# Two gated layers on one Trainium2 core: the layer 0 attention slot in a new order on four engines

## The chip, the cores and the metric

The kernel runs on one core of a Trainium2 chip. The metric is the device time of one execution in microseconds (us); lower is better. The core's engines are TensorE (PE in the profile, its weight loads PEld), VectorE (DVE), ScalarE (ACT), GpSimd (POOL) and SyncE (SP), which here only starts DMAs. Each engine runs its own instruction stream in order; they meet at semaphores.

## The reference

The input is 4 batches of 1024 tokens with 128 features. Two layers follow each other. A layer normalises its input, runs an attention branch and a feed-forward branch on it, and adds attention times silu(feed-forward) to the input. The change lies in the attention of layer 0:

```python
# h: the normalised input after a gated depthwise convolution of width 3
# 16 heads of size 64; keys and values have 4 heads, each used by 4 query heads
kc = k.reshape(B, NH, C, SPLIT, HD)                  # keys in C = 16 chunks of SPLIT = 64
scores = jnp.einsum('bhqd,bhckd->bhcqk', q, kc) * HD ** (-0.5)
w = jax.nn.softmax(scores, axis=-1)                  # softmax inside each chunk
chunk_out = jnp.einsum('bhcqk,bhckd->bhcqd', w, vc)
sum_w = w.sum(axis=-1, keepdims=True)
out = (chunk_out * sum_w).sum(axis=2) / (sum_w.sum(axis=2) + 1e-09)
return out.transpose(0, 2, 1, 3).reshape(B, S, NH * HD) @ w_o.T
```

Every query attends to all 1024 keys, but the softmax has its own maximum and its own sum in each of 16 chunks of 64 keys. Layer 0's feed-forward part picks one of 8 experts for a batch; layer 1 has causal attention with 8 heads and a mixture of 16 experts.

## The kernel before, in words

Layer 0 attention runs as 128 slots. A slot h is one head of one batch with 512 of its queries (4 x 16 x 2 = 128); two neighbouring slots (an even one and the odd one behind it) are a pair, which shares the projection of its queries and its output. The order of a slot is written out by hand, once for each of four engines, in loops `for h in range(...)` whose bodies call small functions. Since work on one head reaches over several slots, a loop body mixes steps of several heads. The steps, by engine:

- TensorE. `scores(h, t)` (L1138, L1139): queries by keys for 128 queries into PSUM banks 0 and 1, two matmuls on 64 rows each, which run side by side; needed only for the maxima. `turn_maxima` (L1149) transposes the maxima. `turned_scores(h, u)` (L1161, L1162): unit u of 8, keys by queries, two fp16 matmuls, with the maxima subtracted in the second; banks 2 and 3 in turn. `sum_chunks` (L1174): sums of the exponentials by chunk, four matmuls on 32 columns each. `spread_inverse` (L1184): spreads the inverses over the rows into bank 5. `products(k, u)` (L1196), called by `quarter(h, q)`: one PV unit of pair k, for both heads, two fp32 matmuls on 64 columns each, accumulated in bank 4 over u = 0 to 7. An even slot has units 5, 6 and 7 of an older pair and unit 0 of the next; an odd slot has units 1 to 4. `project_output` (L1213), `queries` (L1124) and `project_shared` (L1108 for keys, L1113 for values) come in some slots; the last two and the transposed maxima and chunk sums share bank 7.
- ScalarE. `exps(h, u)` (L539): exponential of one turned unit into SBUF. `max_rows` (L530) copies the transposed maxima, `q_leading` (L519, L520) makes the fp16 queries, `whole_queries` (L509, L510) takes projected queries out of bank 7, `copy_shared` (L549 to L557) keys or values, `output` (L564) a pair's result.
- VectorE. `maxima(h, t)` (L792): chunk maxima of one score tile. `invert` (L800): inverse of the sums. `normalize(h, i)` (L806): two units of exponentials times the inverse. `keys_rest` (L784): the low part of new keys, which waits for `copy_shared`. `convolve` (L768, L773) prepares the next batch in slots 13 to 15 of 32, `add_gated` (L813, L816) closes half a batch in slot 3 and 19 of 32.
- GpSimd. `sum_units(h, u)` (L409): adds up the eight units of exponentials, seven adds in a row; `q_rest` (L397): the low part of the queries; `permute` (L388) once a batch.

Waits that bind the order: a turned unit waits for the exponential two units before it (bank reuse); `scores(h, t + 1)` waits for `maxima(h, t)`; `turn_maxima` in slot h waits for the maxima of slot h + 1's head and for bank 7, so for `whole_queries` and `keys_rest` of the slots before; `sum_chunks(h - 1)` waits for the last add of slot h - 1 and for `max_rows(h + 1)`; `spread_inverse` waits for `invert` and for the last normalisation of the head before. Shared keys and values come in twelve odd slots of 32:

```python
SHARED = {1: ("key", 2, 1), 3: ("value", 1, 0), 5: ("key", 3, 0), 7: ("key", 3, 1), 9: ("value", 2, 0),
          11: ("value", 3, 0), 21: ("key", 0, 0), 23: ("key", 0, 1), 25: ("key", 1, 0), 27: ("key", 1, 1),
          29: ("value", 0, 0), 31: ("key", 2, 0)}
```

Those from slot 21 on are for the next batch. Keys with a 1 at the end (the far half) need one more copy on ScalarE.

## Time and profile before

| | |
|---|---|
| median of 3 runs | 3056.15 us (3048.91 to 3057.75) |
| the profiled execution | 3056.32 us, span 3054.5 us |
| TensorE busy | 2800.0 us, 92% of the span |
| VectorE busy | 2228.9 us, 73% |
| ScalarE busy | 1801.6 us, 59% |
| GpSimd busy | 1339.6 us, 44% |
| first and last turned score unit start | 168.5 us and 1797.7 us |

Busy shares are means over a span that holds several stages; the attention of layer 0 takes the stretch between the two times of the last row, and the rest is weights, normalisation and experts ahead of it and layer 1 behind it. A matmul's duration in the records includes its way through the array, so that starts of neighbouring matmuls stand closer than one lasts.

### The profile page before, as it was taken

What the parts mean: (1) busy time and instruction counts of PE and PEld (TensorE: products, weight loads), DVE (VectorE), ACT (ScalarE), POOL (GpSimd) and SP (SyncE); (2) the same over time, 40 slices, a digit from 0 to 9 for tenths busy, and PEclk for the clock granted to TensorE, in tenths of its full rate; (3) what the DMA queues carried; (4) which work ended last, traced back from release to release, by engine and by line L of the source; (5) the groups of instructions that cost most, each with busy time, mean ns of one, the idle gap of its engine ahead of it and who ended that gap; (6) DMA issues with size and microseconds to landing.
All of it is one profiled execution on the core that took longest, in us unless ns stands there. A gap on an engine that the chain in (4) does not pass through costs nothing.

```text
span 3054.5 us, 52922 instructions
## 1 busy us (share of the span) xinstructions
PE 2800.0 (92%) x17488; PEld 1433.7 (47%) x17488; DVE 2228.9 (73%) x3234; ACT 1801.6 (59%) x3510; POOL 1339.6 (44%) x1186
## 2 busy tenths in 40 slices
PE   5879999999999999999999976999979989899898
PEld 3523333333333333333333334777747746667567
DVE  5068887888878888878888865888857557466475
ACT  4356566666566665666666634888855445445454
POOL 1067787777877777877778850000010000000000
PEclk9889999999999999999999985999989999999899
DMA  3000000000000000000000001000000000000000
GB/s 87 1 1 1 1 1 1 1 1 1 1 1 1 1 1 1 1 1 1 1 1 1 1 8 55 1 0 0 0 1 1 1 7 0 7 0 0 7 0 7
DMA packets 25276, 15.42 MB, mean 5 GB/s; under 512 B 7821, under 2 KB 23201, under 8 KB 25121
## 3 DMA queue, kind: packets, MB, share of 16 engines
q1 hardware_dynamic: 25120, 13.43, 1.7%
q8 instruction: 88, 1.44, 0.2%
q14 instruction: 68, 0.55, 0.1%
HBM read 11.33 MB, written 2.10 MB: 4 GB/s over the span
## 4 chain that ended last, share of the span: by engine, by line
PE 77%; DVE 15%; issue 5%; ACT 2%; POOL 0%; DVEq 0%; POOLq 0%; ACTq 0%
PE ps L1196 13%; PE ps L1161 8%; PE ps L1426 7%; PE ps L1162 6%; PE ps L1138 4%; PE ps L1184 4%; DVE big L806 4%; PE ps L1358 3%; DVE negm L792 3%; DVE negm L957 2%; PE ps L1367 2%; PE ps L1213 2%; PE ps L1320 2%; PE ps L1322 2%; PE ps L1321 2%
## 5 line engine op out<-in xcount | busy, mean ns | idle before, releaser
L409 POOL TENSOR_TENSOR att_t<-att_t,big 128x512 f32<-128x512 f32 x768 | 983.7, 1281 | 132.2 <-ACT big L539 62.5
L539 ACT ACTIVATE big<-ps 128x512 f32<-128x512 f32 x1024 | 596.6, 596 | 529.8 <-PE ps L1162 523.1
L792 DVE TENSOR_REDUCE negm<-ps 128x16 f32<-128x1024 f32 x512 | 623.2, 1217 | 141.5 <-PE ps L1139 135.1
L806 DVE TENSOR_TENSOR big<-big,ps 128x1024 f32<-128x1024 f32 x512 | 613.7, 1200 | 27.8 <-PE ps L1184 27.0
L1196 PE MATMUL ps<-big 128*64 128x512 f32 x2048 | 556.3, 623 | 0.7 <-ACT big L564 0.7
L1161 PE MATMUL ps<-qhi,kst 128*128 128x512 f16 x1024 | 398.5, 389 | 0.1
L1162 PE MATMUL ps<-q,kst 128*128 128x512 f16 x1024 | 390.6, 381 | 0.0
L654 ACT ACTIVATE big<-ps 128x512 f32<-128x512 f32 (+3 forms) x384 | 168.1, 489 | 250.9 <-PE ps L1397 188.6
L1426 PEld LDWEIGHTS ps<-vbd,big 128*128 128x128 f32 x2304 | 285.3, 193 | 41.6 <-issue 29.0
L436 POOL COPY wq_dup<-wt 128x64 f32 (+1 forms) x32 | 7.6, 236 | 676.8 <-PE ps L1358 676.7
L1426 PE MATMUL ps<-vbd,big 128*128 (+1 forms) x2304 | 295.9, 275 | 0.0
L1161 PEld LDWEIGHTS ps<-qhi,kst 128*128 128x128 f16 x1024 | 98.8, 96 | 359.4 <-issue 219.6
L409 POOL TENSOR_TENSOR att_t<-big 128x512 f32<-128x512 f32 x128 | 165.2, 1291 | 218.9 <-ACT big L539 218.1
L1138 PE MATMUL ps<-kst,qhi 64*128 64x512 f16 x512 | 200.9, 392 | 57.8 <-DVE negm L792 56.0
L957 DVE TENSOR_REDUCE negm<-ps 128x1 f32<-128x128 f32 (+7 forms) x256 | 191.8, 749 | 45.5 <-PE ps L1370 42.9
L1138 PEld LDWEIGHTS ps<-kst,qhi 64*128 64x128 f16 x512 | 47.4, 93 | 362.2 <-issue 265.2
L1139 PE MATMUL ps<-big,qhi 64*128 64x512 f16 x512 | 201.3, 393 | 0.0
L397 POOL TENSOR_TENSOR q<-big,qhi 64x512 f16<-64x512 f32 x128 | 147.2, 1150 | 111.1 <-ACT qhi L520 111.1
L427 POOL MEMSET kst<- 64x2048 f16 x1 | 2.3, 2283 | 423.1 <-DVE big L917 423.1
L1196 PEld LDWEIGHTS ps<-big 128*64 128x64 f32 x2048 | 102.6, 135 | 172.3 <-issue 169.1
L800 DVE RECIPROCAL zinv<-ps 128x128 f32<-128x128 f32 x128 | 122.2, 955 | 79.8 <-PE ps L1174 75.2
L1320 PE MATMUL ps<-vbd,big 128*128 128x128 f16 x1024 | 178.1, 219 | 1.2 <-DVE big L901 1.1
(211 smaller groups left out, 5077.6 us busy)
## 6 DMA issues: line engine op xcount, KB each, us to landing
x_sb<-in_L_attn_hidden_states SPq DMA_DIRECT2D x4, 512.0 KB, 6.2
big<-in_L_ffn_W SPq DMA_DIRECT2D x8, 256.0 KB
big<-in_L_ffn_w SPq DMA_DIRECT2D x1, 2048.0 KB, 8.3
out_x<-x_sb SPq DMA_DIRECT2D x4, 512.0 KB, 3.2
big<-in_L_attn_Wqkv SPq DMA_DIRECT2D x1, 768.0 KB, 7.6
big<-in_L_attn_w_q SPq DMA_DIRECT2D x1, 512.0 KB, 7.3
big<-in_L_attn_w_o SPq DMA_DIRECT2D x1, 512.0 KB, 5.4
vcur<-in_positions SPq DMA_DIRECT2D x2, 256.0 KB, 3.9
```

Of the source, the lines that this page charges most:

```text
L409: last = nc.gpsimd.tensor_tensor(w, e[:, 0] if u == 1 else w, e[:, u], ALU.add)
L539: nc.scalar.activation(weights_of(h)[:, u, :], ps[:, 2 + u % 2, :], ACT.Exp).then_inc(e_ready, 1)
L792: nc.vector.tensor_reduce(negm[h % 2][:, t, 0:16], s_ps.rearrange("p (u c r) -> p c u r", u=U, c=NCH), mybir.AxisListType.XY, ALU.max, neg ...
L806: nc.vector.tensor_tensor(e, e, ps[:, 5, :].unsqueeze(1).to_broadcast([P, 2, BANK]), ALU.mult).then_inc(p_ready, 1)
L957: nc.vector.tensor_reduce(negm1[:, t % HALF, :], s_ps[:, 0:(t + 1) * P], AX, ALU.max, negate=True).then_inc(s1_max, 1)
L1138: nc.tensor.matmul(ps[:, 0, :], qhi[i][0:D, tile], kst[0:D, g, 0:BANK], start=True, stop=True)
L1139: nc.tensor.matmul(ps[:, 1, :], qhi[i][D:P, tile], far_keys[D:P, g, :], start=True, stop=True).then_inc(s_psum, 1)
L1161: nc.tensor.matmul(dst, kst[:, g, u * P:(u + 1) * P], qhi[i][:, cols], start=True, stop=False)
L1162: nc.tensor.matmul(dst, kst2[:, g, u * P:(u + 1) * P], q2[i][:, cols], start=False, stop=True).then_inc(st_psum, 1)
L1196: last = nc.tensor.matmul(ps[m * D:(m + 1) * D, 4, :], V[:, g, u, :], weights_of(2 * k + m)[:, u, :], start=(u == 0), stop=(u == U - 1))
L1320: nc.tensor.matmul(dst, hi, w_hi, start=(f == 0), stop=False)
L1426: last = nc.tensor.matmul(ps[:, 4 + t % 2, 0:D + 1], big1[:, half, blk, bass.ds(t % HALF * P, P)], v1[:, bass.ds(h, 1), blk, :].rearrange( ...
```

## The change

Only the order of calls changes, on four engines, in layer 0's slots. `sum_units` and `exps` take one unit in place of a range. TensorE issues the first two turned units together, three PV units directly behind the first score tile, the fourth at the slot's end; each of the other score tiles moves behind two turned units or beside PV; `project_shared` and `project_output` move behind the fourth score tile. ScalarE does `max_rows` and `q_leading` ahead of all exponentials of the slot, `copy_shared` behind exponential 5 and `whole_queries` behind exponential 7. VectorE does both late normalisations in a row and `keys_rest`, `add_gated` and `convolve` at the end of the slot. GpSimd does `q_rest` first.

```diff
--- before.py
+++ after.py
@@ -397,25 +397,29 @@
                 nc.gpsimd.tensor_tensor(q2[i][0:D, cols], q_whole[0:D, h % 2], qhi[i][0:D, cols],
                                         ALU.subtract).then_inc(q_ready, 1)
 
-            def sum_units(h, units):
+            def sum_units(h, u):
 
                 e, w = weights_of(h), sums[h % 2]
-                for u in units:
-                    if u == 1 and h >= 2:
-                        pool.wait_ge(z_psum, h - 1)
-                    pool.wait_ge(e_ready, h * U + u + 1)
-                    if u > 1:
-                        pool.wait_ge(sum_step, h * (U - 2) + u - 1)
-                    last = nc.gpsimd.tensor_tensor(w, e[:, 0] if u == 1 else w, e[:, u], ALU.add)
-                    last.then_inc(sum_step if u < U - 1 else sum_ready, 1)
+                if u == 1 and h >= 2:
+                    pool.wait_ge(z_psum, h - 1)
+                pool.wait_ge(e_ready, h * U + u + 1)
+                if u > 1:
+                    pool.wait_ge(sum_step, h * (U - 2) + u - 1)
+                last = nc.gpsimd.tensor_tensor(w, e[:, 0] if u == 1 else w, e[:, u], ALU.add)
+                last.then_inc(sum_step if u < U - 1 else sum_ready, 1)
+
             permute(0)
             for h in range(-4, SLOTS):
-                if h >= 0:
-                    sum_units(h, range(1, 3))
                 if 0 <= h + 3 < SLOTS:
                     q_rest(h + 3)
                 if h >= 0:
-                    sum_units(h, range(3, U))
+                    sum_units(h, 1)
+                    sum_units(h, 2)
+                    sum_units(h, 3)
+                    sum_units(h, 4)
+                    sum_units(h, 5)
+                    sum_units(h, 6)
+                    sum_units(h, 7)
                 if h % (2 * NH) == NH + 2 and h // (2 * NH) + 1 < B and h > 0:
                     permute(h // (2 * NH) + 1)
 
@@ -530,13 +534,12 @@
                     last = nc.scalar.mul(q2[i][MROWS, c0:c0 + P], turned[32 * t:32 * t + 32, :], 0.5)
                 last.then_inc(mt_ready, 1)
 
-            def exps(h, units):
-
-                for u in units:
-                    act.wait_ge(st_psum, h * U + u + 1)
-                    if h >= 4:
-                        act.wait_ge(pv_psum, (h // 2 - 2) * U + u + 1)
-                    nc.scalar.activation(weights_of(h)[:, u, :], ps[:, 2 + u % 2, :], ACT.Exp).then_inc(e_ready, 1)
+            def exps(h, u):
+
+                act.wait_ge(st_psum, h * U + u + 1)
+                if h >= 4:
+                    act.wait_ge(pv_psum, (h // 2 - 2) * U + u + 1)
+                nc.scalar.activation(weights_of(h)[:, u, :], ps[:, 2 + u % 2, :], ACT.Exp).then_inc(e_ready, 1)
 
             def copy_shared(h):
 
@@ -565,26 +568,26 @@
 
             for h in range(-11, SLOTS + 4):
                 here = 0 <= h < SLOTS
-                if here:
-                    exps(h, range(0, 1))
                 if 0 <= h + 1 < SLOTS:
                     max_rows(h + 1)
-                if here:
-                    exps(h, range(1, 2))
                 if 0 <= h + 3 < SLOTS:
                     q_leading(h + 3)
                 if here:
-                    exps(h, range(2, 6))
+                    exps(h, 0)
+                    exps(h, 1)
+                    exps(h, 2)
+                    exps(h, 3)
+                    exps(h, 4)
+                    exps(h, 5)
+                if shared_of(h) is not None:
+                    copy_shared(h)
                 if h % 2 == 0 and pair_left(h) is not None:
                     output(pair_left(h))
                 if here:
-                    exps(h, range(6, 7))
+                    exps(h, 6)
+                    exps(h, 7)
                 if pair_asked(h) is not None:
                     whole_queries(pair_asked(h))
-                if shared_of(h) is not None:
-                    copy_shared(h)
-                if here:
-                    exps(h, range(7, 8))
 
 
             norm_act(1)
@@ -824,26 +827,25 @@
                     maxima(h + 2, 0)
                 if later:
                     normalize(h - 2, 2)
+                    normalize(h - 2, 3)
                 if more:
                     maxima(h + 2, 1)
                 if late:
                     invert(h - 1)
-                if later:
-                    normalize(h - 2, 3)
                 if more:
                     maxima(h + 2, 2)
+                if late:
+                    normalize(h - 1, 0)
+                if more:
+                    maxima(h + 2, 3)
+                if late:
+                    normalize(h - 1, 1)
+                if shared_of(h) is not None:
+                    keys_rest(h)
                 if h % 2 and pair_left(h) is not None and pair_left(h) % (NH // 2) == NH // 2 - 1:
                     add_gated(pair_left(h) // (NH // 2))
                 if 0 < h < SLOTS - 2 * NH and h % (2 * NH) in range(NH - 3, NH):
                     convolve(h // (2 * NH) + 1, h % (2 * NH) - NH + 3)
-                if late:
-                    normalize(h - 1, 0)
-                if more:
-                    maxima(h + 2, 3)
-                if shared_of(h) is not None:
-                    keys_rest(h)
-                if late:
-                    normalize(h - 1, 1)
 
 
             dve.wait_ge(x_ready, B * 2)
@@ -1224,42 +1226,39 @@
                 here, more, late = 0 <= h < SLOTS, 0 <= h + 2 < SLOTS, 0 <= h - 1 < SLOTS
                 if here:
                     turned_scores(h, 0)
+                    turned_scores(h, 1)
                 if 0 <= h + 1 < SLOTS:
                     turn_maxima(h + 1)
-                quarter(h, 0)
                 if more:
                     scores(h + 2, 1)
-                if here:
-                    turned_scores(h, 1)
-                if h % 2 and pair_left(h) is not None:
-                    project_output(pair_left(h))
-                if here:
-                    turned_scores(h, 2)
+                quarter(h, 0)
+                quarter(h, 1)
+                quarter(h, 2)
                 if late:
                     sum_chunks(h - 1)
-                quarter(h, 1)
                 if more:
                     scores(h + 2, 2)
                 if here:
+                    turned_scores(h, 2)
                     turned_scores(h, 3)
-                    turned_scores(h, 4)
                 if late:
                     spread_inverse(h - 1)
+                if here:
+                    turned_scores(h, 4)
+                    turned_scores(h, 5)
                 if more:
                     scores(h + 2, 3)
-                if here:
-                    turned_scores(h, 5)
-                quarter(h, 2)
+                if shared_of(h) is not None:
+                    project_shared(h)
+                if h % 2 and pair_left(h) is not None:
+                    project_output(pair_left(h))
+                if pair_asked(h) is not None:
+                    queries(h)
                 if here:
                     turned_scores(h, 6)
-                if pair_asked(h) is not None:
-                    queries(h)
-                if shared_of(h) is not None:
-                    project_shared(h)
+                    turned_scores(h, 7)
                 if 0 <= h + 3 < SLOTS:
                     scores(h + 3, 0)
-                if here:
-                    turned_scores(h, 7)
                 quarter(h, 3)
```

## Rows read from the trace of the kernel before

**Rows 1.** Windows view: stretch; us; PE, PEld, DVE, ACT, POOL busy; clock, DMA.

```profile
156.90:1797.70 1640.80, 1568.71 (x8142) 570.75 (x8143) 1340.63 (x1194) 1027.07 (x2060) 1282.94 (x1023) 0.99 0.00 1
```

**Rows 2.** Timeline of TensorE, slots 56 to 58: start us, us, engine, line, operation.

```profile
888.91 0.39 PE L1161 MATMUL ps<-qhi,kst 128*128 128x512 f16 x1
...
902.57 0.39 PE L1161 MATMUL ps<-qhi,kst 128*128 128x512 f16 x1
...
903.01 0.27 PE L1149 MATMUL ps<-ident,negm 128*128 128x128 f32 x1
903.22 1.08 PE L1196 MATMUL ps<-big 128*64 128x512 f32 x4
...
906.41 0.42 PE L1174 MATMUL ps<-att_t,chunk_rows 128*32 128x128 f32 x8
906.76 1.08 PE L1196 MATMUL ps<-big 128*64 128x512 f32 x4
...
908.54 0.38 PE L1161 MATMUL ps<-qhi,kst 128*128 128x512 f16 x1
...
909.09 1.13 PE L1184 MATMUL ps<-zinv,row_chunks 128*128 128x128 f32 x8
910.15 0.39 PE L1138 MATMUL ps<-kst,qhi 64*128 64x512 f16 x1
...
912.46 1.02 PE L1108 MATMUL ps<-vcur,wk_dup 128*128 128x512 f32 x2
913.41 0.39 PE L1138 MATMUL ps<-kst,qhi 64*128 64x512 f16 x1
...
913.73 0.39 PE L1161 MATMUL ps<-qhi,kst 128*128 128x512 f16 x1
...
914.27 1.08 PE L1196 MATMUL ps<-big 128*64 128x512 f32 x4
915.28 0.39 PE L1161 MATMUL ps<-qhi,kst 128*128 128x512 f16 x1
...
917.75 0.39 PE L1138 MATMUL ps<-kst,qhi 64*128 64x512 f16 x1 [0.74 <-DVE negm L792]
...
928.24 0.39 PE L1161 MATMUL ps<-qhi,kst 128*128 128x512 f16 x1
```

**Rows 3.** Timeline of TensorE in the start and the drain of the stage.

```profile
165.38 0.60 PE L1138 MATMUL ps<-kst,qhi 64*128 64x512 f16 x1 [1.33 <-DVE negm L792]
...
165.92 2.07 PE L1108 MATMUL ps<-vcur,wk_dup 128*128 128x512 f32 x2
167.92 0.60 PE L1138 MATMUL ps<-kst,qhi 64*128 64x512 f16 x1
...
168.46 0.50 PE L1161 MATMUL ps<-qhi,kst 128*128 128x512 f16 x1
...
1814.40 5.37 PE L1196 MATMUL ps<-big 128*64 128x512 f32 x24
```

**Rows 4.** Timeline of ScalarE, VectorE and GpSimd in slot 57.

```profile
903.83 1.10 ACT L530 ACTIVATE q<-ps 32x128 f16<-32x128 f32 x4
...
906.90 0.96 DVE L800 RECIPROCAL zinv<-ps 128x128 f32<-128x128 f32 x1 [1.02 <-PE ps L1174]
...
909.96 6.92 POOL L409 TENSOR_TENSOR att_t<-att_t,big 128x512 f32<-128x512 f32 x5
...
910.25 1.22 DVE L806 TENSOR_TENSOR big<-big,ps 128x1024 f32<-128x1024 f32 x1 [0.19 <-PE ps L1184]
...
914.61 0.69 DVE L784 TENSOR_TENSOR kst<-ps,kst 64x512 f16<-64x512 f32 x1 [2.00 <-ACT kst L552]
...
915.92 0.60 ACT L539 ACTIVATE big<-ps 128x512 f32<-128x512 f32 x1 [0.85 <-PE ps L1162]
```

**Rows 5.** Timeline of VectorE and GpSimd at a convolve step.

```profile
766.51 1.27 POOL L409 TENSOR_TENSOR att_t<-att_t,big 128x512 f32<-128x512 f32 x1 [0.40 <-ACT big L539]
...
767.98 3.23 DVE L773 SCALAR_TENSOR_TENSOR hcur<-xnt,conv_wg,hcur 128x1024 f32<-128x1024 f32 x1
768.85 6.30 POOL L409 TENSOR_TENSOR att_t<-att_t,big 128x512 f32<-128x512 f32 x4
```

## Prediction, on record before the change was run

> **What bounds the kernel now.** I read the page first, for the share of each engine and the granted clock; then one row that covers layer 0 attention (the windows view); then the timeline of TensorE through one slot; then the same microseconds on the other engines. The attention stage lasts 1640.8 us of the 3054.5 us span. In it TensorE is busy 1568.7 us (96%), VectorE 1340.6, GpSimd 1282.9 and ScalarE 1027.1, at a mean granted clock of 0.99, that is 2.4 GHz nearly throughout [rows 1]. All 128 slots lie in it, 12.8 us each. Divided by 128 the others have 10.5, 10.0 and 8.0 us of work in a slot. So TensorE sets the pace, and VectorE and GpSimd stand close behind it.
>
> The reader should look at the start times of the matmuls, not at their durations: starts stand closer together than one lasts. Slot 57 runs from 902.57 to 915.28, 12.71 us, with no idle TensorE anywhere [rows 2]. Its cost has two parts. One is streaming: a turned score unit (two fp16 matmuls, full array) costs 0.44, a PV unit about 0.86. The other is a toll each time the tile shape changes between 128x128, 64-row (scores), 64-column (PV) and 32-column (chunk sums). A PV unit followed by another kind costs 1.01 (914.27 to 915.28), while six PV units in a row last 5.37 us: less the last one's 1.08, that is 0.86 a unit [rows 3]. A turned unit ahead of PV costs 0.54 (913.73 to 914.27) in place of 0.44. A score pair ahead of a turned unit costs 0.32 (913.41 to 913.73) [rows 2]. A seam thus costs 0.10 to 0.15. The transposition of the maxima is the exception: 0.21 before PV, no toll to be seen.
>
> A second cost stands in some even slots. Slot 58 lasts 12.96 (915.28 to 928.24) and slot 56 lasts 13.66 (888.91 to 902.57), where the steps of an even slot sum to 11.82 (worked out below; slot 57 has the output projection on top). The stall is at 917.75: the score pair waits for the maxima on VectorE [rows 2]. Its cause is one slot back. keys_rest (0.69 us) stands ahead of a normalisation in VectorE's order and waited 2.00 us for ScalarE's copies of the key bank [rows 4]; all of VectorE's order queued behind it, the next slot's maxima too.
>
> **The change, part by part.** No instruction is added or removed, and no DMA is touched. All of it is order.
>
> *TensorE's seams.* From the code, an even slot before: ts0, tm, PV, S, ts1, ts2, chunks, PV, S, ts3, ts4, spread, S, ts5, PV, ts6, queries, S, ts7, PV: fifteen changes of shape, counting the one into the next slot. After: ts0, ts1, tm, S, PV, PV, PV, chunks, S, ts2, ts3, spread, ts4, ts5, S, queries, ts6, ts7, S, PV: ten. With the steps from the rows the old order sums to 0.44+0.21+1.01+0.32+0.44+0.54+0.35+1.01+0.32+0.44+0.55+1.06+0.32+0.54+1.01+0.44+0.95+0.32+0.54+1.01 = 11.82 (turned unit to chunks is taken as to PV, queries as the key projection, 0.95). The new one: 0.44+0.44+0.21+0.32+0.86+0.86+1.01+0.35+0.32+0.44+0.55+0.96+0.44+0.54+0.32+0.86+0.44+0.54+0.32+1.01 = 11.23. Some steps stand in no row of before: tm to scores (I take 0.24, a little over the 0.21 to PV), PV to chunks (1.01, as to any other kind), chunks to scores (0.35, as to PV), scores to PV and to queries (0.32, as to ts; in the start, where a score matmul lasts 0.60 in place of 0.39, scores to a key projection costs 0.54, 165.38 to 165.92, and scores to ts 0.54 as well, 167.92 to 168.46) [rows 3], spread to ts (1.06 less a seam). That gives 11.26; I take 0.55 us less. Bounds: a toll that doesn't shrink leaves 0; if all five seams are of the dear kind (0.15) it is 0.75. I take 0.55, and the same in odd slots, whose projections only move. Leaving out the first and last four slots, where TensorE waits for others, 120 x 0.55 = 66 us.
>
> *The keys.* keys_rest now stands behind the slot's last normalisation. Does it still wait? New key projection: starts at 8.06 in the slot. In the trace the copies' end, so keys_rest, comes 2.15 after the projection's start (912.46 to 914.61) [rows 2, 4], 0.6 more for a far key: 10.2 to 10.8. VectorE is free at about 10.5 (below). So the wait of 2.00 shrinks to 0.3 at most, and nothing but the next maxima stands behind it. Half the key slots cost 1.14 and half 1.85 in the slot after (12.96 and 13.66 less 11.82). There are 26 of them past the start: 5, 7, 21, 23, 25, 27, 31, eight in each of the next two batches, three in the last. 26 x 1.5 = 39 us. Bounds 0 and 39.
>
> *What is late next.* Each engine's new slot, in us from TensorE's ts0, with the trace's lags: a turned unit reaches ScalarE 0.64 after its start (915.28 to 915.92), chunks reach VectorE after 0.49, spread after 1.16 [rows 2, 4].
> ScalarE: tm at 0.88, the four max_rows copies (1.10) end at 2.3, two query copies (taken as an exponential, 0.60) at 3.5, exps 0 and 1 at 4.1 and 4.7. TensorE wants exp 0 at 4.8 (ts2): 0.7 spare. In even slots exp 7 ends at 10.7 and whole_queries at 11.9, 0.65 into the next slot, where tm waits for it at 0.88: 0.2 spare, the tightest place.
> GpSimd: q_rest from 3.6, the first add at 4.75, the second when exp 2 is there at 6.2, five more at 1.41 from start to start (five take 6.92, one 1.27) [rows 4, 5], done at 14.5, that is 3.3 in the next slot. TensorE wants it at 4.14 (chunks): 0.8 spare. As a loop: chunks, ts2, exp 2, six adds, next chunks: 10.5 against 11.26.
> VectorE: chunks at 4.14, reciprocal 4.65 to 5.6; spread at 5.8 doesn't wait; normalise at 7.0, maxima 3 at 8.2, normalise to 10.5, then maxima 0 of the next, done at 0.5 in the next slot. TensorE wants them at 1.1: 0.6 spare. It idles 1.0 before the reciprocal.
> So PV's units find their normalised weights a slot old, and no steady wait is left.
>
> *Convolve and add_gated* also move behind the last normalisation; each delays maxima 0 as it did. Taken at no gain and no loss, within 3 us. One convolve step took 3.23 us while four adds beside it took 6.30, so 1.67 from start to start against 1.41 elsewhere [rows 4, 5]; the new place lies beside the adds too. By the Trainium skill (GPSIMD Engine Reference, Specifications) GpSimd's SBUF interfaces are shared with VectorE, with contention where VectorE reads two SBUF inputs; the trace agrees, and no other large VectorE instruction of a slot has two.
>
> The sum: 3054.5 less 66 less 39 is 2949.5 us of span. The profiled execution took 1.8 us more than its span and stands at the median of the runs. So 2951 us.
>
> **The rivals.**
> *Dearer seams.* A score pair is short (0.32 with its toll), and fp32 weights must be in place behind them: twice before PV and once before queries or a projection. If these loads are laid bare, 0.05 to 0.2 each, 0.3 a slot, then 120 x 0.3 = 36 us go back: 2987. Against it: the 0.54 into a key projection, whose weights are fp32 too, is no more than the 0.54 into ts [rows 3]. The Trainium skill (TensorE: Matmul & The Clock Gate, Step-by-step: what each phase is for) lets a weight load run ahead only where row groups don't conflict or the background buffer is free, and 64-row scores ahead of full rows might conflict. By that rule the time would be this rival's; no row of before shows it at the full clock.
> *The transposition waits for whole_queries.* Spare is 0.2. If ScalarE ends 0.5 later, every second slot waits 0.3: 62 x 0.3 = 19, 2970.
> *VectorE eats the gain.* If its stretch from chunks to maxima 0 is 1.4 longer than I reckon, the 0.6 spare is gone and 0.8 a slot is lost, all of the 105 us: 3056, no change. Nothing in the rows is that long.
> *Slower: GpSimd stretches.* With VectorE denser, adds at the 1.67 seen beside the convolve would make 7 x 1.67 + 1.1 = 12.8 us a slot, more than the mean of now with convolve and start in it; at 1.71 it is 13.1, and 128 x 0.3 = 38 us are lost: 3094. It decides from 1.67 an add on. Against it: adds take 1.41 now, beside a VectorE that is busy 82% of the stage [rows 1, 4].
> *Better than reckoned.* Seams of 0.15: 120 x 0.2 = 24 less, 2927.
>
> **How the numbers follow.** Forecast 0.62 (2935 to 2965). Dearer seams 0.17. Transposition 0.10. Better 0.05. No change 0.03. Slower 0.03. Range 2928 to 2993: it takes in the first three cases and leaves out 0.1 to 0.2. A difference of 0.3% (9 us) is about what this measurement can tell. Faster 0.94, same 0.03, slower 0.03.
>
> **What would show it.** Slot starts 11.26 apart in even slots (11.8 before), 12.1 in odd slots with a key, and no 12.96 or 13.66; PV units 0.86 apart inside the three; scores to PV 0.32; the wait of L1138's scores on maxima in convolve and add_gated slots alone; keys_rest waiting under 0.5. I am wrong if steady slots show an idle TensorE ahead of tm, chunks or S, or if scores to PV costs over 0.45.

## The result, and the profile after

The changed kernel takes 2913.94 us (median of 4 runs, 2911.27 to 2916.08) against 3056.2 us before: a ratio of 0.9539, 95% interval 0.952 to 0.9557, so 4.6% faster. The record said 2951, with a range from 2928 to 2993: the direction was right, and the gain, 142 us, was a third larger than the 105 of the record and outside the range.

The profiled execution's span fell from 3054.5 to 2910.1 us, by 144.4. From the first to the last turned score unit it was 1629.2 us (168.5 to 1797.7) and is now 1487.2 (169.15 to 1656.37): 142.0 of the 144.4 come from inside the slots.

The windows view of layer 0 attention after the change answers to [rows 1]; columns are the stretch, its length, busy us of PE, PEld, DVE, ACT and POOL, the granted clock and the DMA figures:

```profile
157.60:1656.40 1498.80, 1478.09 (x8143) 614.14 (x8144) 1327.82 (x1194) 992.81 (x2060) 1294.06 (x1022) 0.99 0.00 1
```

TensorE is busy 98.6% of a stretch that is 142 us shorter, VectorE 89%, GpSimd 86%. The last two do what they did, in less time.

The timeline of TensorE after, slot 57 (a key slot, 838.41 to 850.46) and slot 58 (an even slot, 850.46 to 861.61), answers to [rows 2]:

```profile
838.41 0.39 PE L1163 MATMUL ps<-qhi,kst 128*128 128x512 f16 x1
...
839.49 0.39 PE L1140 MATMUL ps<-kst,qhi 64*128 64x512 f16 x1
...
850.46 0.39 PE L1163 MATMUL ps<-qhi,kst 128*128 128x512 f16 x1
...
851.33 0.27 PE L1151 MATMUL ps<-ident,negm 128*128 128x128 f32 x1
851.53 0.39 PE L1140 MATMUL ps<-kst,qhi 64*128 64x512 f16 x1
...
851.85 2.80 PE L1198 MATMUL ps<-big 128*64 128x512 f32 x12
854.58 0.43 PE L1176 MATMUL ps<-att_t,chunk_rows 128*32 128x128 f32 x8
854.94 0.39 PE L1140 MATMUL ps<-kst,qhi 64*128 64x512 f16 x1
...
855.26 0.39 PE L1163 MATMUL ps<-qhi,kst 128*128 128x512 f16 x1
...
855.70 0.38 PE L1163 MATMUL ps<-qhi,kst 128*128 128x512 f16 x1
...
856.13 1.11 PE L1186 MATMUL ps<-zinv,row_chunks 128*128 128x128 f32 x8
857.08 0.38 PE L1163 MATMUL ps<-qhi,kst 128*128 128x512 f16 x1
...
858.36 1.13 PE L1126 MATMUL ps<-hcur_odd,wt 128*128 128x512 f32 x2
859.32 0.38 PE L1163 MATMUL ps<-qhi,kst 128*128 128x512 f16 x1
...
861.61 0.39 PE L1163 MATMUL ps<-qhi,kst 128*128 128x512 f16 x1
```

Three things are to be seen. The key slot lasts 12.05 (12.71 before) and the slot behind it 11.15 (12.96 or 13.66 before): no key slot leaves a stall. Scores ahead of PV cost 0.32 (851.53 to 851.85), as taken, and three PV units up to the chunk sums 2.73, as 0.86 + 0.86 + 1.01 had it. An even slot of the record was 11.26, and it is 11.16. And the step from a turned unit to the spread of the inverses is 0.43 (855.70 to 856.13), where [rows 2] have 0.55 (908.54 to 909.09). The record carried that 0.55 over as a price. The experiments show that 0.12 of it was a wait.

VectorE's timeline after, in the key slot, answers to [rows 4]:

```profile
843.02 0.96 DVE L803 RECIPROCAL zinv<-ps 128x128 f32<-128x128 f32 x1 [0.88 <-PE ps L1176]
...
847.57 1.21 DVE L809 TENSOR_TENSOR big<-big,ps 128x1024 f32<-128x1024 f32 x1
848.81 0.69 DVE L787 TENSOR_TENSOR kst<-ps,kst 64x512 f16<-64x512 f32 x1
849.56 1.22 DVE L795 TENSOR_REDUCE negm<-ps 128x16 f32<-128x1024 f32 x1
```

keys_rest does not wait here (2.00 before), and VectorE idles 0.88 ahead of the inverse (0.78 in slot 58), where the record had 1.0. But the inverse has no time to spare on its other side. VectorE's row in slot 58 and that of TensorE's weight loads:

```profile
855.07 0.96 DVE L803 RECIPROCAL zinv<-ps 128x128 f32<-128x128 f32 x1 [0.78 <-PE ps L1176]
```

```profile
856.08 0.97 PEld L1186 LDWEIGHTS ps<-zinv,row_chunks 128*128 128x128 f32 x8 [0.28 <-DVE zinv L803]
```

The inverse ends at 856.03, and the first weights of its spread load at 856.08, right behind it. The record let the spread wait for nothing; c_split below shows that it loses about 0.06 in an even slot.

Where the 142.0 us come from, worked out from the starts of the slots, classed by the code's slot numbers:

| | slots | gain each | gain | on record |
|---|---|---|---|---|
| every slot's own length | 120 | 0.66 | 79 | 66 |
| stall behind key slots | 26 | 1.49 | 39 | 39 |
| slots 13 to 16 of three batches (convolve), beyond their 0.66 | 12 | 1.64 | 20 | 0 |
| slots around add_gated, beyond their 0.66 | 15 | 0.22 | 3 | 0 |
| odd slots without shared projection, beyond their 0.66 | 10 | 0.20 | 2 | 0 |
| first four, last three | 7 | -0.1 | -1 | 0 |

### The profile page after: what moved, and what is told of

The parts are those of the page before. It is cut to its first block, busy times and chain, and to the rows that moved or that the text cites. A ratio compares the mean times of both kernels' runs of the same rounds, so it can differ in the third digit from the quotient of the medians.

```text
span 2910.1 us, 52922 instructions
## 1 busy us (share of the span) xinstructions
PE 2705.9 (93%) x17488; PEld 1476.3 (51%) x17488; DVE 2215.9 (76%) x3234; ACT 1768.1 (61%) x3510; POOL 1352.5 (46%) x1186
## 4 chain that ended last, share of the span: by engine, by line
PE 85%; DVE 10%; issue 2%; ACT 2%; POOL 1%; DVEq 0%; POOLq 0%; ACTq 0%
PE ps L1198 16%; PE ps L1163 8%; PE ps L1425 7%; PE ps L1164 7%; PE ps L1140 5%; PE ps L1186 4%; PE ps L1357 4%; DVE negm L959 2%; PE ps L1126 2%; PE ps L1366 2%; PE ps L1319 2%; PE ps L1321 2%; PE ps L1320 2%; PE ps L1391 2%; PE ps L1305 2%
## 5 line engine op out<-in xcount | busy, mean ns | idle before, releaser
L542 ACT ACTIVATE big<-ps 128x512 f32<-128x512 f32 x1024 | 556.3, 594 | 294.5 <-PE ps L1164 291.4
L1198 PE MATMUL ps<-big 128*64 128x512 f32 x2048 | 496.8, 606 | 1.4 <-DVE big L809 1.4
L534 ACT ACTIVATE q<-ps 32x128 f16<-32x128 f32 x512 | 137.0, 268 | 155.6 <-PE ps L1151 151.1
L1198 PEld LDWEIGHTS ps<-big 128*64 128x64 f32 x2048 | 125.0, 136 | 208.4 <-issue 175.0
L903 DVE TENSOR_TENSOR big<-big 128x1024 f16<-128x1024 f32 x128 | 155.8, 1217 | 30.3 <-ACT big L624 30.3
```

Of the source, the lines that this page charges most:

```text
L542: nc.scalar.activation(weights_of(h)[:, u, :], ps[:, 2 + u % 2, :], ACT.Exp).then_inc(e_ready, 1)
L1198: last = nc.tensor.matmul(ps[m * D:(m + 1) * D, 4, :], V[:, g, u, :], weights_of(2 * k + m)[:, u, :], start=(u == 0), stop=(u == U - 1))
```

## The experiments

The twelve kernels, with the span of each profiled execution as its difference to 3054.5 us, and the stretch from the first to the last turned unit as its difference to 1629.2 us. The a's and b's put parts of the change into the kernel before; the c's and d alter the changed kernel.

| kernel | span | slots |
|---|---|---|
| a_norm | -19 | -15 |
| a_keys | -27 | -29 |
| a_conv | -20 | -20 |
| a_dve | -74 | -62 |
| b_pe | +139 | +140 |
| b_pe_norm | +5 | +2 |
| b_pe_dve | -87 | -86 |
| c_act | -90 | -92 |
| c_pool | -118 | -119 |
| c_split | -107 | -109 |
| c_norm | +2 | +2 |
| d_four | -78 | -78 |
| the changed kernel | -144 | -142 |

Only the slots' order was edited, so the second column is the better measure. In a_dve the two differ by 12 us, gained outside the slots; that execution was granted a mean clock of 0.971, the three other runs of a_dve 0.964 to 0.966.

**a_norm: one normalisation ahead of the inverse.**

```diff
+                if later:
+                    normalize(h - 2, 3)
                 if late:
                     invert(h - 1)
-                if later:
-                    normalize(h - 2, 3)
```

> The kernel before with one edit on VectorE: the fourth normalisation of head h - 2 stands ahead of the inverse, not behind it. Theory 1 (the step from a turned unit to the spread of the inverses, 0.55 before and 0.43 after, held a wait of 0.11 on that normalisation in every slot, which I took for part of a seam): the step falls to 0.43 and the time by about 120 x 0.11 = 13 us, to 3043. Theory 2 (the 0.11 is the toll of 0.10 for loading fp32 weights behind turned units, and the new order hides it some other way): no change, 3056, and the step stays 0.55.

Measured: 3037.53 us, ratio 0.9947 (0.9931 to 0.9964). The timeline of TensorE:

```profile
970.14 0.38 PE L1161 MATMUL ps<-qhi,kst 128*128 128x512 f16 x1
...
970.57 1.05 PE L1184 MATMUL ps<-zinv,row_chunks 128*128 128x128 f32 x8
971.56 0.39 PE L1138 MATMUL ps<-kst,qhi 64*128 64x512 f16 x1
```

The step is 0.43, and the spread itself takes 0.99 to the scores where [rows 2] have 1.06. An even slot falls from 11.82 to 11.63: 0.19 of it was a wait on VectorE. The old order had inverse, then normalisation, and the spread needs both. The trace of before shows it when one looks for it. VectorE's normalisation behind the inverse and TensorE's weight load for the spread:

```profile
907.78 1.16 DVE L806 TENSOR_TENSOR big<-big,ps 128x1024 f32<-128x1024 f32 x1
```

```profile
909.05 0.97 PEld L1184 LDWEIGHTS ps<-zinv,row_chunks 128*128 128x128 f32 x8 [0.41 <-issue]
```

The normalisation ends at 908.94, and the weights load at 909.05. No idle time stands in TensorE's row of matmuls, because the record of the matmul before it lasts longer than its start-to-start distance. Theory 1 holds, with 0.19 in place of 0.11. The slots behind key slots (12.95 and 13.66) and the four at a convolve, taken together, gain nothing here, so that all slots together gain 15 us and not 120 x 0.19 = 23.

The rest of an even slot's gain, 11.63 to 11.16, is 0.47, for five changes of tile shape less. Step by step, from the starts of an even slot in both traces, it isn't 0.09 five times: 0.31 come from PV (two exits from it less, at 0.15 each), 0.13 from the turned units, 0.04 from the spread.

**a_keys: keys_rest behind the last normalisation.**

```diff
+                if late:
+                    normalize(h - 1, 1)
                 if shared_of(h) is not None:
                     keys_rest(h)
-                if late:
-                    normalize(h - 1, 1)
```

> The kernel before with one edit on VectorE: keys_rest stands behind the slot's last normalisation. Theory 1 (the whole loss in slots behind a key slot comes from VectorE's queue standing behind keys_rest): 26 x 1.5 = 39 us less, 3017. Theory 2 (the new order of TensorE and ScalarE is needed as well, since the old one asks for the key bank's copies late, behind exponential 6): half of it at most, 3036 or more.

Measured: 3027.23 us, ratio 0.9915 (0.9899 to 0.9932). Slots behind key slots last 11.95 and 12.66, where they lasted 12.96 and 13.66: each gains 1.0, 26 us in all, and 0.13 or 0.84 of stall stays. So in the old order of the other engines, the place on VectorE gives two thirds of the 1.49 that the whole change gives. Neither theory had it: it lies between them. Which engine holds the rest is for c_act.

**a_conv: add_gated and convolve at VectorE's slot end.**

```diff
-                if h % 2 and pair_left(h) is not None and pair_left(h) % (NH // 2) == NH // 2 - 1:
-                    add_gated(pair_left(h) // (NH // 2))
-                if 0 < h < SLOTS - 2 * NH and h % (2 * NH) in range(NH - 3, NH):
-                    convolve(h // (2 * NH) + 1, h % (2 * NH) - NH + 3)
...
                 if late:
                     normalize(h - 1, 1)
+                if h % 2 and pair_left(h) is not None and pair_left(h) % (NH // 2) == NH // 2 - 1:
+                    add_gated(pair_left(h) // (NH // 2))
+                if 0 < h < SLOTS - 2 * NH and h % (2 * NH) in range(NH - 3, NH):
+                    convolve(h // (2 * NH) + 1, h % (2 * NH) - NH + 3)
```

> The kernel before with one edit on VectorE: add_gated and convolve stand behind the slot's last normalisation. Theory 1 (place alone: in the new place nothing but the next maxima waits, and convolve's long durations come from meeting GpSimd's adds at a bad moment and stay as they fall): about 15 to 23 us less, 3033 to 3041. Theory 2 (what was on record: each delays the maxima as before): within 3 us of 3056. The durations of the nine convolve steps in the stage show whether a step can last 1.28 beside adds: 1.28 or 2.3 to 3.2.

Measured: 3036.0 us, ratio 0.9943 (0.9927 to 0.996). Theory 1: the gain lies in its 15 to 23. Slots 45 to 48 last 12.05, 11.82, 12.35, 12.20 where they lasted 13.48, 14.03, 14.03, 11.82. At the old place the convolve stood ahead of a normalisation, the fourth maxima and the second normalisation; at the new one only the next slot's first maxima are behind it, and VectorE's idle time ahead of the inverse takes up most of the delay. Its durations changed as well, which the section on the hardware takes up: the three convolve steps of slots 45 to 47 took 7.35 us in all and now take 4.84. That is 2.5 of the 4.9 us that the four slots gain, so their duration is half of the gain at most, and the rest is place. add_gated gains little in the new place: slot 51 goes from 13.50 to 12.05, but slot 52 from 11.82 to 13.08.

**a_dve: the whole new VectorE order alone** (the three edits together).

> The kernel before with the whole new VectorE order and the old order on the other three engines. Theory 1 (the three VectorE effects add up, and the seams are TensorE's alone): 13 + 39 + 20 = 72 us less, 2984. Theory 2 (VectorE's order pays only with the others' new orders): under 40 less, 3016 or more.

Measured: 2991.87 us, ratio 0.9803 (0.9786 to 0.9819). Theory 1: the slots of the three edits add up to 64, all together give 62. Of the change's 142 us, 62 are had without touching TensorE's order.

**b_pe: the new TensorE order alone** (the diff's TensorE part on the kernel before).

> The kernel before with the new TensorE order alone; ScalarE, VectorE and GpSimd in the old order. Theory 1 (seams are worth 0.55 a slot and the VectorE effects don't come with them): 66 us less, 2990, with the wait of 0.11 and the key stalls still there. Theory 2 (the new TensorE order without the others' makes new waits, since the old VectorE order normalises and finds maxima late for it): less than 40 us gained, 3016 or more, or slower.

Measured: 3195.24 us, ratio 1.047 (1.0444 to 1.0497). The order that holds the seams is 4.7% slower by itself. Timelines of TensorE and VectorE in one slot:

```profile
1000.19 0.43 PE L1174 MATMUL ps<-att_t,chunk_rows 128*32 128x128 f32 x8
...
1002.86 1.13 PE L1184 MATMUL ps<-zinv,row_chunks 128*128 128x128 f32 x8 [0.96 <-DVE big L806]
```

```profile
1000.68 0.96 DVE L800 RECIPROCAL zinv<-ps 128x128 f32<-128x128 f32 x1 [1.88 <-PE ps L1174]
1001.55 1.16 DVE L806 TENSOR_TENSOR big<-big,ps 128x1024 f32<-128x1024 f32 x1
1002.63 1.21 DVE L792 TENSOR_REDUCE negm<-ps 128x16 f32<-128x1024 f32 x1
```

In the new TensorE order the chunk sums come late and the spread soon after them. VectorE idled 1.88 until the sums came, then did the inverse and the normalisation that it could have done in that idle time, and the spread started 2.67 after the chunk sums; after the change it is 1.55 (854.58 to 856.13). That is 1.12 in every slot. On top, slots behind key slots last 14.27 or more.

**b_pe_norm: b_pe and the edit of a_norm.**

> The new TensorE order on the kernel before, plus the one VectorE edit of a_norm (fourth normalisation ahead of the inverse). In b_pe the spread of the inverses waited 1.12 in every slot (1.55 from the turned unit ahead, in place of 0.43) behind inverse and that normalisation. Theory 1 (that queue is what made b_pe slow): 120 x 1.12 = 134 us less than b_pe, about 3061, with stalls of 2 to 4 behind key slots still there. Theory 2 (the old ScalarE order is what TensorE waits for): under 60 less, over 3135.

Measured: 3061.06 us, ratio 1.0029 (1.0018 to 1.0039). Theory 1, to the microsecond: one step on VectorE moves the time by 134 us. Even slots are 11.16, as in the changed kernel; what keeps the kernel slow is mainly the slots behind key slots, 13.1 to 15.5, and slots 35, 67 and 99, where add_gated and a value projection fall together: 17.5 to 18.2. Odd slots are 0.26 longer than in the changed kernel too. TensorE waits 85.4 us in 47 cases for maxima:

```profile
PE ps L1138 <- DVE negm L792: 85.4, 47, 3.8
```

**b_pe_dve: new TensorE and VectorE orders, old ScalarE and GpSimd.**

> The new TensorE and VectorE orders; ScalarE and GpSimd in the old order. Theory 1 (TensorE and VectorE orders make the gain; the old GpSimd order costs 24, as c_pool showed): 2938, the ScalarE order adding under 10. Theory 2 (ScalarE must have max_rows, the query copies and the key copies in their new places): 2960 or more, with waits of TensorE on exponentials.

Measured: 2970.3 us, ratio 0.9717 (0.9693 to 0.9741). Theory 2. ScalarE's and GpSimd's orders are worth 56 us together, not 24 and a little, and 56 is less than the 50 and 24 that c_act and c_pool lose by themselves. The odd slots say why: with either old order, or with both, they are 0.26 to 0.28 longer, so that this loss comes once. The line of the waits view on VectorE's wait for the key copies reads as in c_act below:

```profile
DVE kst L784 <- ACT kst L552: 54.1, 28, 2.3
```

**c_norm: the changed kernel with the fourth normalisation back behind the inverse.**

```diff
                 if later:
                     normalize(h - 2, 2)
-                    normalize(h - 2, 3)
...
                 if late:
                     invert(h - 1)
+                if later:
+                    normalize(h - 2, 3)
```

> The changed kernel with one VectorE step taken back: the fourth normalisation of head h - 2 behind the inverse. Theory 1 (in the new TensorE order it lies on the path from the chunk sums over the inverse to the spread): 1.1 a slot slower, 120 x 1.1 = 132 us, 3046, so this one step decides whether the rest pays. Theory 2 (VectorE's idle time ahead of the inverse absorbs it): 20 to 30 us slower at most, 2944.

Measured: 3055.79 us, ratio to the kernel before 1.0011 (1.0 to 1.0021): with this step taken back nothing of the gain is left. Even slots are 12.30, which is 1.14 more than 11.16. The timeline of TensorE shows the wait of b_pe again:

```profile
1009.01 1.13 PE L1187 MATMUL ps<-zinv,row_chunks 128*128 128x128 f32 x8 [0.96 <-DVE big L809]
```

**c_act: the changed kernel with ScalarE's old order** (exponential 0 first, exponential 1 behind max_rows; whole_queries and copy_shared between exponentials 6 and 7).

> The changed kernel with ScalarE in the old order (exponential 0 first, key copies and whole_queries between exponentials 6 and 7). Theory 1 (ScalarE has time to spare; only the late key copies matter, 13 us as the gap between a_keys and what was reckoned for it): 2915 to 2930. Theory 2 (GpSimd's adds start with exponential 1 and end earlier if ScalarE does exponentials first, and nothing else suffers): 2905 to 2914.

Measured: 2964.43 us, ratio 0.9707 (0.9691 to 0.9723), 50 us slower than the changed kernel. Both theories missed. Two waits came. Where whole_queries stands ahead of exponential 7, the second turned unit of the next slot, an odd one, waits for the bank; and copy_shared behind exponential 6 makes keys_rest late. From the timelines of TensorE and VectorE and from the waits view, the last line being that of the changed kernel:

```profile
1007.60 0.39 PE L1166 MATMUL ps<-qhi,kst 128*128 128x512 f16 x1
...
1008.29 0.39 PE L1166 MATMUL ps<-qhi,kst 128*128 128x512 f16 x1
```

```profile
1019.82 0.69 DVE L790 TENSOR_TENSOR kst<-ps,kst 64x512 f16<-64x512 f32 x1 [1.59 <-ACT kst L555]
```

```profile
DVE kst L790 <- ACT kst L555: 54.1, 28, 2.3
```

```profile
DVE kst L787 <- ACT kst L555: 8.9, 15, 1.9
```

The turned units stand 0.69 apart (0.44 after the change), and keys_rest waits 54.1 us in all against 8.9. Both waits account for the loss: some 60 odd slots are 0.26 longer, 16 us, and the 26 slots behind key slots last 12.06 or 12.78 in place of 11.16, 1.26 on the mean, 33 us. So in the new order of the others, ScalarE's part holds 1.26 of the 1.49 behind a key slot, where a_keys gave VectorE's place 1.0: the shares depend on what stands already, and don't add up. ScalarE has the most idle time of the four compute engines and still holds 50 us by its order alone.

**c_pool: the changed kernel with q_rest between the second and third add.**

```diff
-                if 0 <= h + 3 < SLOTS:
-                    q_rest(h + 3)
                 if h >= 0:
                     sum_units(h, 1)
                     sum_units(h, 2)
+                if 0 <= h + 3 < SLOTS:
+                    q_rest(h + 3)
```

> The changed kernel with GpSimd in the old order (q_rest between the second and the third add). Theory 1 (GpSimd has 0.8 us to spare in a slot, order inside it doesn't matter): within 4 us of 2914. Theory 2 (its chain of adds is near the limit, and q_rest ahead of all adds fills time in which GpSimd waits for exponentials anyway, so that the old order ends the adds up to 1.1 later): TensorE waits for the adds at the chunk sums, 0.3 or more a slot, 36 us or more slower, 2950 and up.

Measured: 2938.26 us, ratio 0.9628 (0.9604 to 0.9652), 24 slower than the changed kernel. Most even slots are unchanged at 11.16; odd slots with a key last 12.31 to 12.35 in place of 12.05. In slot 57 the last add ends 4.35 us into the slot, where it ended at 3.43, and TensorE asks for the chunk sums at 4.12: they start at 4.40, and this 0.28 is what odd slots lose. In slot 58 the add ends at 3.35, in time. Theory 2's mechanism holds, in half of the slots, and its 36 us or more did not come.

**c_split: the third PV unit behind the chunk sums.**

```diff
-                quarter(h, 2)
                 if late:
                     sum_chunks(h - 1)
+                quarter(h, 2)
```

> The changed kernel with one edit on TensorE: the third PV unit stands behind the chunk sums, so the same work has one more change of tile shape (64 columns, 32 columns, 64 columns, scores). Theory 1 (each change of shape costs 0.10 to 0.15 wherever it stands): the slot grows by about 0.12 and the time by 12 to 18 us, to 2926 to 2932. Theory 2 (only runs between PV and 128x128 work cost, or the gain came from the waits): within 3 us of 2914.

Measured: 2947.41 us, ratio 0.965 (0.9625 to 0.9675), 33 slower, outside the ranges of both theories. Even slots grow by 0.09, from 11.16 to 11.25. The timeline of TensorE in slot 58 shows that this is a difference of two terms:

```profile
867.06 1.94 PE L1198 MATMUL ps<-big 128*64 128x512 f32 x8
868.93 0.42 PE L1176 MATMUL ps<-att_t,chunk_rows 128*32 128x128 f32 x8
869.28 1.08 PE L1198 MATMUL ps<-big 128*64 128x512 f32 x4
870.30 0.39 PE L1140 MATMUL ps<-kst,qhi 64*128 64x512 f16 x1
...
871.49 1.05 PE L1186 MATMUL ps<-zinv,row_chunks 128*128 128x128 f32 x8
872.38 0.38 PE L1163 MATMUL ps<-qhi,kst 128*128 128x512 f16 x1
```

Three PV units and the chunk sums take 3.24 (867.06 to 870.30) where the changed kernel takes 3.09 (851.85 to 854.94): the second exit from PV costs 0.15. The spread takes 0.89 where it takes 0.95 after the change: with the sums, and so the inverse, earlier, it no longer waits, and 0.06 come back. So theory 1's mechanism holds, at its upper price. Odd slots grow by 0.26, because the chunk sums are now asked for 0.9 earlier and GpSimd isn't done. This line of the waits view is TensorE's weight load for the chunk sums:

```profile
PEld ps L1176 <- POOL att_t L408: 106.8, 109, 2.5
```

In the same stretch (168 to 1650 us) it was 68.1 us in 83 cases after the change. The edit moved two things at once, and only its even slots speak for the seam.

**d_four: the fourth PV unit moved from the slot's end to the others**, two ahead of the slot's first score pair and two behind it.

```diff
-                k, u = (h // 2 - 2, 5 + q) if h % 2 == 0 and q < 3 else (h // 2 - 1, 0 if h % 2 == 0 else 1 + q)
+                k, u = (h // 2 - 2, 4 + q) if h % 2 == 0 else (h // 2 - 1, q)
...
                 if more:
                     scores(h + 2, 1)
-                quarter(h, 0)
-                quarter(h, 1)
                 quarter(h, 2)
+                quarter(h, 3)
```

(The first two stand ahead of `scores(h + 2, 1)`, and the one at the slot's end is gone. The score pair still parts the PV units, so a slot has two runs of PV as before and ten changes of shape, and not one less as expected: the run says nothing on seams.)

> The changed kernel with all four PV units of a slot together, two ahead of the slot's first score pair and two behind it, and none at the slot's end (each unit comes one place later). It has one change of tile shape less. Theory 1 (seams): about 0.12 a slot less, 120 x 0.12 = 14 us, 2900. Theory 2 (GpSimd is close behind: its loop of chunk sums, exponential 2, six adds takes 10.5 to 11): the slot can't get shorter than it is, 2914 or slower, with TensorE waiting for the adds.

Measured: 2978.36 us, ratio 0.9758 (0.9733 to 0.9782), 64 slower than the changed kernel. Theory 2's sign, by another mechanism: not the adds, but the transposition of the maxima.

```profile
842.46 0.30 PE L1151 MATMUL ps<-ident,negm 128*128 128x128 f32 x1 [0.65 <-ACT big L514]
```

It waits for ScalarE's whole_queries (L514), which frees its bank. This is the record's second rival. In the changed kernel the PV unit at the slot's end, 1.01 long, stands between exponential 7 and the transposition and hides that copy; without it the copy is bare. The wait comes in the odd slots, behind the even ones in which queries are projected: the transposition starts 1.67 into slot 57 (0.87 after the change), and odd slots last 12.0 without a projection and 12.96 or more with a key, against 11.19 and 12.05. Even slots, at 11.24, are no shorter than 11.16 either.

## Why the prediction was wrong, point by point

**The seams.** Right in the mechanism and nearly in size: ten changes of shape in place of fifteen, put at 0.55 a slot, measured 0.47 (11.63 in a_norm to 11.16), after the 0.06 that the spread now waits for the inverse. The steps that no row of before showed (scores to PV, to queries, chunks to scores, PV to chunks) came out as taken. One was dearer: queries to a turned unit 0.96 (858.36 to 859.32), not 0.86.

**The step that failed in every slot** is "turned unit to spread of the inverses, 0.55", used in both sums as a price. It held a wait of VectorE's making, 0.19 in all with what the spread itself lost. The change removes it, and the record's two sums cancelled it. With 0.47 and 0.19 the slot's own gain is 0.66 where 0.55 stood: 120 x 0.11 = 13 us of the miss.

**The keys.** Right: 26 x 1.49 = 39 us. That the wait would fall from 2.00 to under 0.5 held too. But the record took its 39 at the upper bound and named VectorE's place as the cause. That place alone gave 1.0 a slot (a_keys), and with ScalarE's old order in the changed kernel only 0.23 of the 1.49 is left (c_act). That the full 1.49 came rests on both.

**The step that failed outright** is "Convolve and add_gated also move ... each delays maxima 0 as it did. Taken at no gain and no loss, within 3 us." The maxima are delayed, but little waits: VectorE's idle time ahead of the inverse, reckoned in the same prediction at 1.0 a slot, takes the delay up, and the convolve became shorter (3.23 and 2.33 before, 1.28 after). It was worth 20 us and 3 us, the larger part of the miss. The whole miss is 39 us of span (2949.5 forecast, 2910.1 measured): 13 from the slot's length, 23 from these two, 2 from a small wait in ten odd slots that the record left out, 2 outside the slots, less 1 in the first and last slots.

**What is late next.** Two spare times held: in slot 57 of the changed kernel the adds end 0.7 before TensorE asks (0.8 on record), and whole_queries ends 0.4 before the transposition (0.2 on record). The third did not: the inverse, put 0.2 ahead of its spread, is as late as it can be and holds the spread by 0.06. The rivals that make the kernel slower did not come in the changed kernel, and what came was better than the one called better, and for other reasons. The rival of dearer seams is refuted: fp32 weights behind a 64-row score pair cost 0.32 like fp16 ones. The page of the Trainium skill that the record took for it (TensorE: Matmul & The Clock Gate, Step-by-step: what each phase is for) also lets a load run ahead if it goes to the background buffer, so the measurement doesn't contradict the page; it speaks against the record's guess that 64-row scores would hold such a load up. GpSimd's adds lie 1.42 apart in a slot without convolve (six in 8.38), so the slower rival's 1.67 did not come. That 1.67 was a mean over adds of which one had waited and lasted 2.07.

**What the record did not see at all** is how much the parts depend on each other. It priced TensorE's order at 66 us and the keys at 39 side by side, and had no price for one without the other. Alone, TensorE's order loses 139 us of span, and taking one normalisation back costs 147, all of the 144 gained. The direction came out right all the same, for the forecast was made for all four orders together.

## What to carry to other kernels

Before a distance between two starts is used as a price, look for what else could have ended it: the end of every producer that the second instruction waits for. With pipelined matmuls a wait of 0.12 us left no idle time in the engine's own row. When an order over several engines is dealt out anew, try each engine's part alone and each part taken back: here one instruction's place on VectorE decided between 4.6% faster and nothing, and the engine with the most idle time held 50 us by its order. Such prices don't add up: c_act and c_pool lose 50 and 24, and both old orders together 56.

## What the runs showed of the hardware

The second and third convolve steps (L773), which read two SBUF operands, last as long as if they waited their turn with GpSimd's instructions. Such a step (1024 elements) lasts 1.28 us with GpSimd idle, in the kernel's start. Beside GpSimd's adds it lasted 2.33 and 3.23 before, and 1.28 each time after. The lines of the convolve step in the source view, before and after (min, median and max in ns):

```profile
L773 DVE SCALAR_TENSOR_TENSOR hcur_odd<-xnt,conv_wg,hcur_odd x4: 2316/2774/3228, 354.1 to 1196.8; 128x1024 f32<-128x1024 f32 x4
```

```profile
L776 DVE SCALAR_TENSOR_TENSOR hcur_odd<-xnt,conv_wg,hcur_odd x4: 1277/1278/1278, 349.3 to 1107.3; 128x1024 f32<-128x1024 f32 x4
```

What differs is the moment. Timelines of VectorE and GpSimd, the kernel before:

```profile
781.77 1.16 POOL L397 TENSOR_TENSOR q<-big,qhi 64x512 f16<-64x512 f32 x1
782.88 3.48 POOL L409 TENSOR_TENSOR att_t<-att_t,big 128x512 f32<-128x512 f32 x2
```

```profile
782.91 2.33 DVE L773 SCALAR_TENSOR_TENSOR hcur<-xnt,conv_wg,hcur 128x1024 f32<-128x1024 f32 x1
```

The step is issued 0.03 after an add has started; that add ends at 784.15 (it lasts 1.27), and the step ends 1.09 later, at 785.24. The add that follows is recorded at 2.07 in place of 1.27: it waited for the step in turn. In the case of 3.23 ([rows 5]) the step is issued during q_rest, which ends at 768.89; the next add starts at 768.85, without a gap, and the step gets through only behind that add too: 1.27 after 768.85 is 770.12, and 1.09 on is 771.21. In the changed kernel it is issued 0.2 before an add ends, with a gap of 0.14 before the next, and slips in. By the same reckoning every one of the 84 such steps in the attention stages of the fourteen traces ends 1.08 us or more behind the end of the GpSimd instruction ahead of it, and lasts 1.28 where that is no reason to last longer: a_norm (3.45, 2.95), a_conv (2.39, 1.48), a_dve (2.14, 1.67) and c_pool (1.95) too. It holds the other way round as well: the add that starts during a step ends 1.12 to 1.14 behind the step's end. Two operands are not the only condition, for the first step (L768), which reads one, is held in the same way: 0.81 alone and in the changed kernel's stage, 1.79 before. The Trainium skill (GPSIMD Engine Reference, Specifications) has contention where VectorE reads two SBUF inputs or runs in a 2-port mode. The traces agree for the steps with two inputs; whether L768 runs in a 2-port mode no trace shows. The price is the rest of the other's instruction, 0 to 1.3 us, or two of them where GpSimd's follow each other without a gap. No experiment changed the moment alone, and the recorded ends of GpSimd's instructions are rough, so the taking of turns is read from these durations and not shown by a run of its own.
